# Order of ScalarE's layer-0 relus in a three-layer interaction network on eight cores

## The edit

The four turned relus and the direct half keep their operands and their count, and get places of their own in ACT's list. With E the place at which the two plain relus stand (three behind the last unit of layer 0, or that unit itself in the first step), the turned relus stood at E+1 (two) and E+2 (two, and the direct half). Now they stand in a short step at E, E+1, E+1 and E+2, the direct half at E+2. In a full step they stand at E, E+3, E+3 and E+4, the direct half at E+5. A full step's last two split units have their high parts at E+2 and E+3, and the next step's first one at E+5; a high part comes first at its place.

```diff
+    ACT_TURN, ACT_DIRECT = [(0, 1, 1, 2), (0, 3, 3, 4)], [2, 5]
...
-            def turn_layer0(s, half):
+            def turn_layer0(s, quarter):
 
                 w = WIDE[s]
-                if s == 0:
+                if s == 0 and quarter % 2 == 0:
                     act.wait_ge(h_first_half, 2)
-                for part in range(2):
-                    to, first = half * H + part * TURN, (1 - part) * TURN
-                    nc.scalar.activation(hs[to:to + TURN, s % 2, 1, 0:w], Z0[first:first + TURN, 0:w], ACT.Relu,
-                                         bias=bias_sb[first:first + TURN, B_0:B_0 + 1]).then_inc(h_turned, 1)
-                if half == 0:
-                    return
+                to, first = quarter * TURN, (1 - quarter % 2) * TURN
+                nc.scalar.activation(hs[to:to + TURN, s % 2, 1, 0:w], Z0[first:first + TURN, 0:w], ACT.Relu,
+                                     bias=bias_sb[first:first + TURN, B_0:B_0 + 1]).then_inc(h_turned, 1)
+
+            def direct_layer0(s):
+                w = WIDE[s]
                 if s >= 2:
                     act.wait_ge(summed, sum(CHUNKS[:s - 1]))
                 nc.scalar.activation(direct[H:O, s % 2, 0:w], Z0[H:O, 0:w], ACT.Relu,
...
-                    for half in range(2):
-                        if q == END[0][s] + (ACT_Z0 if s else 0) + 1 + half:
-                            turn_layer0(s, half)
+                    for quarter, behind in enumerate(ACT_TURN[R[s] == ROWS]):
+                        if q == END[0][s] + (ACT_Z0 if s else 0) + behind:
+                            turn_layer0(s, quarter)
+                    if q == END[0][s] + (ACT_Z0 if s else 0) + ACT_DIRECT[R[s] == ROWS]:
+                        direct_layer0(s)
```

## The computation

```python
def _cin(x, Ws, bs):                     # x: rows x 32 fields x 32
    h = x
    directs = []
    for i, (W, b) in enumerate(zip(Ws, bs)):        # 128, 128 and 1 outputs
        z = jnp.einsum('bhd,bmd,ohm->bod', h, x, W.reshape(O, H, F))
        z = jax.nn.relu(z + b[None, :, None])
        if i < n_layers - 1:
            half = O // 2
            h, direct = (z[:, :half, :], z[:, half:, :])
        else:
            direct = z
        directs.append(direct)
    return jnp.sum(jnp.concatenate(directs, axis=1), axis=-1)
...
h = jnp.concatenate([_cin(e, ...), dense_ctx], axis=1)
h = jnp.maximum(h @ W_top1 + b_top1, 0.0)
h = jnp.maximum(h @ W_top2 + b_top2, 0.0)
y = h @ W_top3
```

## The kernel as it stood

| | |
|---|---|
| time, median of 3 runs | 336.02 us (335.6 to 337.84) |
| profiled execution | 336.05 us |
| its span, slowest core | 334.2 us (cores 325.9 to 334.2 us) |
| PE busy | 306.5 us (92%), 920 matmuls |
| DVE busy | 269.5 us (81%) |
| ACT busy | 228.9 us (68%), 733 instructions |
| GpSimd busy | 97.3 us (29%) |
| granted TensorE clock, by core | 0.990 to 1.000 |
| DMA | 143 GB/s on average |

### Profiler output for the unedited kernel

The page is one execution under the profiler, slowest core; times in us unless marked ns, Lnnn a source line. Parts: engine busy times, 40 slices in busy tenths (PEclk is TensorE's granted clock), DMA queues, the critical chain, the costliest instruction groups (busy, mean ns, idle before and its releaser), DMA issues.

```text
span 334.2 us, 3370 instructions; the slowest of 8 cores (325.9 to 334.2 us)
## 1 busy us (share of the span) xinstructions
PE 306.5 (92%) x920; PEld 164.9 (49%) x920; DVE 269.5 (81%) x248; ACT 228.9 (68%) x733; POOL 97.3 (29%) x69
## 2 busy tenths in 40 slices
PE   0785999997899799989998999989998999899997
PEld 0452545444355445545555455554554555445475
DVE  3246979967698799879996999789987999698950
ACT  4134356598329697868787796959796878789623
POOL 4671038865800078204850197000000000000000
PEclk9978999999999999999999999999999999999999
DMA  6488638289479875353716381635232001500000
GB/s 123 120 209 206 183 111 257 56 222 315 162 178 319 295 182 209 96 208 121 267 6 253 110 302 29 251 112 201 113 135 117 2 1 16 235 0 1 2 0 0
DMA packets 16261, 47.83 MB, mean 143 GB/s; under 512 B 2849, under 2 KB 8498, under 8 KB 12530
## 3 DMA queue, kind: packets, MB, share of 16 engines
q1 hardware_dynamic: 13474, 45.63, 41.4%
q0 software_dynamic: 2048, 1.05, 3.8%
q10 hardware_dynamic: 720, 0.93, 1.3%
HBM read 44.53 MB, written 3.08 MB: 142 GB/s over the span
## 4 chain that ended last, share of the span: by engine, by line
DVE 29%; PE 25%; issue 15%; ACT 11%; DMA 5%; POOL 3%; SPq 1%; DVEq 0%; ACTq 0%
PE Z_even L770 15%; DVE plain L648 13%; DVE raw L648 10%; PE Z L770 5%; ACT hs L479 4%; DVE low L657 4%; DMA xh<-fields_scratch 3%; POOL gath L424 3%; ACT high L460 2%; ACT direct L485 2%; ACT r L520 1%; PE Z_even L825 1%; ACT hs L469 1%; DMA gath<-table,rows_sb 1%; DVE low L660 1%
## 5 line engine op out<-in xcount | busy, mean ns | idle before, releaser
L424 POOL DMA_INDIRECT gath<-table,rows_sb x64 | 96.6, 1509 | 106.9 <-DVE v L670 68.5
L460 ACT ACTIVATE high<-raw 128x1024 fp32r<-128x1024 f32 (+2 forms) x61 | 60.7, 995 | 58.5 <-DVE raw L648 49.5
L657 DVE TENSOR_TENSOR low<-raw,high 128x1024 fp32r<-128x1024 f32 x53 | 64.8, 1223 | 21.7 <-ACT high L460 21.7
L770 PE MATMUL Z_even<-plain,w_sb 128*128 128x512 f32 x168 | 78.7, 606 | 3.5 <-DVE plain L648 3.5
L648 DVE TENSOR_TENSOR plain<-xs,hs 128x1024 f32<-128x1024 f32 (+2 forms) x45 | 59.9, 1338 | 5.3 <-ACT hs L469 4.4
L770 PE MATMUL Z<-plain,w_sb 128*128 128x512 f32 x128 | 59.3, 601 | 2.8 <-DVE plain L648 2.2
L770 PE MATMUL Z_odd<-plain,w_sb 128*128 128x512 f32 x132 | 60.5, 595 | 0.0
L770 PEld LDWEIGHTS Z_even<-plain,w_sb 128*128 128x128 f32 x168 | 32.0, 194 | 36.6 <-issue 32.8
L648 DVE TENSOR_TENSOR raw<-xh,hs 128x1024 f32<-128x1024 f32 x39 | 46.9, 1220 | 3.8 <-issue 3.7
L509 ACT ACTIVATE direct<-direct 128x32 f32<-128x32 f32 x224 | 47.7, 214 | 0.2
L509 ACT ACTIVATION_READ_ACCUMULATOR direct<-direct 128x1 f32 x224 | 41.8, 187 | 0.0
(11 more groups left out here) (82 smaller groups left out, 265.2 us busy)
## 6 DMA issues: line engine op xcount, KB each, us to landing
xs<-fields_scratch SPq DMA_DIRECT2D x14, 1024.0 KB, 7.2
xh<-fields_scratch SPq DMA_DIRECT2D x14, 1024.0 KB, 6.3
y<-fields_scratch SPq DMA_DIRECT2D x7, 512.0 KB, 3.8
xf<-fields_scratch SPq DMA_DIRECT2D x7, 512.0 KB
fields_scratch<-gath SPq DMA_DIRECT2D x21, 128.0 KB
xh<-fields_scratch SPq DMA_DIRECT2D x4, 512.0 KB, 9.7
gath<-table,rows_sb POOLq DMA_INDIRECT x64
w_sb<-w SPq DMA_DIRECT2D x1, 1024.0 KB
```

The source lines that it names most:

```text
L424: nc.gpsimd.indirect_dma_start(gath[:, slot, g * D:(g + 1) * D], None, table, bass.IndirectOffsetOnAxis(rows_sb[:, at:at + 1], 0)).then_in ...
L460: nc.scalar.activation(to, src, ACT.Copy).then_inc(high_done, 1)
L657: nc.vector.tensor_tensor(low[:, place, 0:w], raw[:, of, 0:w], high[:, place, 0:w].bitcast(f32), ALU.subtract).then_inc(low_done, 1)
L770: last = nc.tensor.matmul(Z[:, cols], weights, features[:, cols], start=(at + k == 0), stop=end and k == len(passes) - 1)
```

## A guess before measuring

The prediction took ACT's order behind layer 0 to hold up DVE and PE, with PE setting the pace afterwards: 336.0 - 6.2 (PE's waits) - 3.0 (hidden gaps) = 326.8 us, given as 327 us, 80% range 323.5 to 331.5 us.

## Timing with the edit

Change in run time: -3.1%.

The changed kernel took 325.56 us (median of 4 runs, 325.2 to 327.4) against 336.38 us for the kernel before in the same comparison (335.6 to 337.84). The ratio is 0.9693, 95% interval 0.9649 to 0.9737: 3.1% faster, and 10.8 us between the medians. In the profiled executions the span of the slowest core fell from 334.2 to 325.6 us, and the median of the eight cores from 329.7 us to 319.3 us. The slowest core lost part of its gain to the clock: TensorE's granted clock was 0.50 from 315 to 320 us of its span, and its last stretch, from the last start of the second-layer product `G`, took 15.7 us against 12.3 us before.

A forecast was written before the change was run, and what follows sets the result against it.

The forecast's parts named there:

- PE would set the pace afterwards: Full steps: DVE, busy 32.59 us against PE's 35.04 in about one step, stays ahead; PE sets the pace at 326.8 us.
- the last high part comes about 4.4 us earlier: ACT behind layer 0: one 1.1 us relu leaves ahead of the first of two high parts, 3.3 us from between them.
- the moved relus would be through in time: ACT: three relus run before the next step's first high part, ending about when DVE has made its raw product.
- The feared case: Three relus and direct half hold up next step's first high part and z1h relus: 343 us at worst, 337 more likely.
- the turned half is wanted four products later: Moved turned relus ahead of the next step's first high part: their output is needed only four products later.
- PE's 6.2 us of recorded waits for high parts: PE's waits of 3.7 + 2.5 us, once in each of six late steps; nearly all expected back.
- 0.5 us a step hidden under matmuls whose ends are modelled: Short gaps behind the stall, hidden in PE's busy time: estimated 0.5 us a step, 3 us in six.
- 3.3 us between two high parts: ACT's last two turned relus (2.23 us) and direct half (1.11 us), standing before the step's last high part.
- The prediction's sum: Whole kernel: 336.0 us less 6.2 us of PE's waits and 3.0 us of hidden gaps gives 326.8 us.
- its case for the other side: Next step's first high part and z1h relus held up; PE loses about 1.2 us more than before in six steps.

The follow-up runs named there:

- the first four runs: Edits of the changed kernel, against 338.33 us before: direct half alone 335.96 us; gap cleared, first two turned relus left 328.82; all relus in one block 330.1; short steps undone 328.9.

## Looking back

### Why the prediction was right, and where its reasoning was loose

**The main cause.** In the kernel before, ACT held its last high parts of each full step back behind turned relus that were not needed yet. With the turned relus alone at their new places the kernel took 325.22 us against 335.12 us, a ratio of 0.970, and the whole change 0.969. A full step fell from 35.92 to 34.13 us, which is PE busy without a gap. PE makes the second-layer product `G` once a step, and the starts of `G` place the gain: the five intervals between them in the late full steps fell by 1.79 us each, 9.0 us; the stretch ahead of these, from the first start to the third, by 1.9 us (62.4 to 60.5 us, medians of the eight cores); the last interval by 0.3 us (26.4 to 26.1 us). That makes 11.2 us, and the median times differ by 336.38 - 325.56 = 10.8 us.

**That PE would set the pace afterwards: right in the late full steps.** The prediction said that DVE, with 32.6 us of work in a step of nearly 36 us, would stay ahead once nothing held it, and that PE would then be the limit. After the change PE is busy 34.14 us of 34.14 us, DVE 32.68 us.

**That the last high part comes about 4.4 us earlier: right.** It started 9.0 us behind the start of the plain relus before, and 4.35 us behind it after (a pair of high parts that ends 5.4 us after the relus' start, less one high part of 1.06 us), 4.65 us less. DVE's waits for high parts fell from 3.3 to 0.5 us a step.

**That the moved relus would be through in time: right for the next high part, wrong in one step for their own reader.** After the change ACT was idle for 0.35 us before that part, waiting for DVE's raw product. The margin was narrow: with all four turned relus and the direct half in one block ahead of it, DVE waited 2.1 us for it and the step took about 34.7 us. The feared case, time won at one stall and lost at the next, did not come true in the late full steps, though it did for the direct half moved by itself. It did come true in part in the first full step. The prediction said that the turned half is wanted four products later. That holds in the late steps, where the last turned relu stands four units ahead of its reader. Behind the first full step's layer 0 only three units of the step before follow, not six, so that it stands one unit ahead, and DVE waited 2.7 us there for a turned relu, a wait that the kernel before doesn't have. No run tested earlier places in that step alone.

**The size of the gain: a little small, 9.2 us forecast and 10.8 measured.** The forecast was PE's 6.2 us of recorded waits for high parts, said to come once in each of six late steps, and 0.5 us a step hidden under matmuls whose ends are modelled, an estimate that no row of the profile backs. The kernel before has five such waits of 0.8 us in the late steps and one of 2.1 us in the first full one. In the five steps PE's recorded idle time was 0.96 us each (35.93 - 34.97), and its busy time for the same 104 matmuls fell by a further 0.83 us: the hidden part was mis-sized, 0.8 us where 0.5 was put. The rest, about 2.2 us, came ahead of these steps and behind them, where PE's 1.9 us wait for the relus ahead of `G` went and was partly replaced by the new waits. The prediction didn't count that wait. That its total lay within 2 us of the measured gain is in part luck: a step's gain was put too small, the number of such steps too large.

**What counted as removed: wrong in part.** The prediction put the turned relus and the direct half together as 3.3 us between two high parts. They weren't alike. With only the direct half moved, to the change's place, the kernel took 335.96 us against 338.33 us (0.993), and a step 35.60 us. Two paths through ACT were almost equally long: DVE's, its work and its waits for high parts, 32.6 + 3.3 = 35.9 us; and one that goes from the end of layer 0 on PE over the relus, the last high part, DVE's next raw product, the next high part and the z1h relus (ACT's relus of the step before, which PE needs for `G`) back to PE. How nearly equal they were shows at the start of the plain relus, which began 0.06 us behind the end of ACT's own high part (172.17 us) and 0.04 us behind the end of layer 0 on PE (172.19 us, as modelled). The prediction's sum counted only the first; z1h stood only in its case for the other side. The direct half left the second path at one place and came back into it at another, ahead of z1h. Put behind z1h, still alone, it brought a step to 34.80 us and the kernel to 328.83 us against 335.12 us (0.981). In the whole change the direct half also stands ahead of z1h, and there it is harmless in the late steps: PE has no wait for z1h in its step. So the sum came out near not because each of the 3.3 us counted, but because more was moved than needed and PE's own work cut off the rest.

**What stays open.** The change's places in the two short steps were undone in one run: ratio 0.9725 against 0.9693 for the whole, with intervals that overlap. The middle values differ by 0.3%, and whether that is the short steps' was not settled. On its cores the interval between the first two starts of `G` was 23.4 to 24.2 us, against 23.3 to 23.8 us with the whole change and 25.4 to 26.6 us before, so that part of the gain isn't theirs.

### What to carry to other kernels

An engine that takes its work in order is also a place in everybody else's path: ask of each of its instructions who waits for it and how soon, and put those whose readers come late behind those whose readers are waiting, even when the engine itself is idle a fifth of the time. Before moving an instruction, follow all paths that pass its new place as well as its old one; at one new place a relu of 1.1 us was worth 0.3 us a step, at another, two places further on, 1.1 us. Look also at the first and the last round of the loop by themselves, where the readers come at other distances. And bound the gain by the next limit from the same profile, here PE's own work in a step, which a window that begins and ends at the same instruction of two steps gives.

### What the runs showed of the hardware that was not expected

Recorded PE idle time understated what PE lost. A step's stalls cost it 1.79 us; 0.96 us of that stood as idle time, and 0.83 us as busy time of the same 104 matmuls.

PE's clock shows in the time nearly in full. In the run with the short steps undone the step of core 5 took 34.13 us at a granted clock of 1.00, that of core 2, on the same chip in the same execution, 35.23 us at 0.97, with PE busy throughout in both (columns as in the windows above):

```profile
181.73:216.96 35.23, 35.23 (x103) 19.34 (x102) 32.73 (x28) 28.69 (x99) 15.42 (x8) 0.97 0.52 167
```

That is 3.2% more time for 3% less clock, and 1.1 us is over half of what the change saves in a step. A mean of 0.97 lies just under the upper of the clock's two levels (2.4 GHz); PE had been busy without a gap in the steps ahead on both cores. It isn't so only where PE has no idle time: with the direct half moved alone, a step took 35.60 us at 1.00 on one core and 36.98 us at 0.96 on another, with PE idle for 0.6 us in both. The chip of the first four runs had mean clocks of 0.96 to 0.99 in every profiled execution, and the kernel before was the slowest there (338.33 us against 336.38 and 335.12 us); that the clock is the whole reason was not shown.
